# The convolution's bias moved from a GpSimd addition into ScalarE's last-tap product

## The chip, the cores and the metric

The kernel runs on one core of one Trainium2 chip. The metric is the device time in microseconds of one launch, the median of three runs.

## What is computed

x has 4 batches, 1024 steps and 512 features. A state-space block is added to it:

```
xr, gate = split(x @ W_in.T)                 # 1024 channels each
xr = xr + t_emb                              # per batch and channel
xc = silu(causal conv of 4 taps per channel(xr) + b_conv)
xn = layernorm(xc) * ln_g + ln_b
Bm, Cm, dt = split(xn @ W_xproj.T);  dt = tanh(dt @ W_dt.T + b_dt) * 0.01
Ad = 1 + dt * (-tanh(A_log));  Bd = Bm * min(norm(xn), 1)
h = clip(h * ad + bd * x_t, -10, 10);  y_t = sum over 16 states of c * h     # 1024 steps in order
out = x + ((y + D * xn) * silu(gate)) @ W_out.T
```

## The kernel before

Time is cut into 32 chunks of T = 32 steps; a chunk has TOK = 128 tokens (4 batches by 32 steps). Each of the five engines runs one program of its own, written out by hand, and they meet only at semaphores. In iteration k (from -3 to 32) the scan of chunk k runs, and beside it the front work of later chunks (input projection, convolution and silu for chunk k + 3; normalization for k + 2; states' inputs, gate and D * xn for k + 1) and the output of chunk k - 1. The inner iterations are a loop, the outer ones are written out. Iterations -3 to -1 have no scan, so their front work lies bare; products of the convolution are made in iterations -3 to 28.

**The scan.** VectorE does two instructions a step: L889 makes w = g * decay + input, with the input from one of four PSUM banks xb, and L894 clips it into g. TensorE fills the banks two steps at a time (bring_pair, L363). All else that TensorE does is put by hand at steps t of the iteration: t = 1 the transposes to tokens (to_tokens, L426, quad 0 into b_bank, quad 1 into a_bank), t = 5 to 8 the projection of quad 0 (XR0_AT) and t = 14, 15, 16, 18 that of quad 1 (XR1_AT), both by in_quad (L338) into b_bank, t = 11 and 21 to_channels (L447) of the two halves into a_bank, t = 17 select (L437), t = 23 to 27 and 28 to 31 the gate's two quads (L338 into a_bank and b_bank), L401 the output product, L378 the sum over states.

**The two shared banks.** a_bank and b_bank are PSUM banks through which one job after another goes. TensorE waits for a_free or b_free before it opens one for the next job (open_a, open_b), and ScalarE raises these once it has read the last. The order of jobs is fixed by A_... and B_... at the top.

**The convolution.** A quad is 4 blocks of 128 channels. ScalarE's tap_products (L610) multiplies each block by each of the 4 taps' weights: 16 ACTIVATEs of 128 x 128 (L617) from b_bank into taps[quad], then b_free. conv (L214), mostly on GpSimd, adds the four shifted products (L221, L224), copies the last 3 columns to the front as history (L225, taps_free) and adds conv_bias, the bias per channel and batch (L229); in three of the earliest cases VectorE does it. ScalarE's silu (L604) of the result into xc then frees cv, which both quads use, for the next conv. ScalarE's order in an iteration is: L575 and L661 to L673 copies, L678, y_sum of the chunk before, x_g, normalization L690, products of quad 0, parts, squares and norm (L644, L645, L698), times_d(0) (L631), L702 to L705 the decay, rows_out (L575), **products of quad 1, times_d(1)**, middle parts (L719), product_out (L591), silu(0), gates(0), silu(1), turned_out (L584, y_sum), u_turned (L736), gates(1) (L601). times_d makes D * xn from a_bank and frees it; gates(1) frees b_bank for to_tokens of the next iteration.

Of the kernel before, what the change touches and what calls it, by code (L numbers as in the profile page):

```python
# [7 lines left out]
ALU = mybir.AluOpType  # L8
ACT = mybir.ActivationFunctionType

P = 128
B, S, DM, DI, NS = 4, 1024, 512, 1024, 16
TAPS = 4
T = 32
NCH = S // T
TOK = B * T
# [15 lines left out]
HIST = TAPS - 1  # L32
# [18 lines left out]
def job_a(k, place):  # L51

    if isinstance(k, int):
        if k == -3:
            return 0
        if k == -2:
            return 1 + (A_TOK1, A_XT, A_UT).index(place)
        if k == NCH - 3:
            return 8 * k + 12 + (A_TOK1, A_XG, A_BK0, A_SEL, A_BK1, A_GATE0, A_UT).index(place)
        if k == NCH - 2:  # L60
            return 8 * k + 11 + (A_XG, A_BK0, A_SEL, A_BK1, A_GATE0).index(place)
    return k * 8 + (12 + place)


def job_b(k, place):

    if isinstance(k, int):
        if k == -3:
            return (B_XR0, B_XR1).index(place)
        if k == -2:  # L70
            return 2 + (B_TOK0, B_XR0, B_XR1).index(place)
        if k == NCH - 3:
            return 4 * k + 9 + (B_TOK0, B_GATE1).index(place)
        if k == NCH - 2:
            return 4 * k + 7
    return k * 4 + (9 + place)


def build(nc, x, vec, w_in, w_out, w_bc, w_dtx, w_dt, nvec, sel, ident, perm, mask, out):
    with ExitStack() as ctx:  # L80
        def sb(name, shape, dt=F32):
            return ctx.enter_context(nc.sbuf_tensor(name, shape, dt))

        def ps(name):
            return ctx.enter_context(nc.psum_tensor(name, [P, 512], F32))

        def sem(name):
            return ctx.enter_context(nc.semaphore(name))
# [7 lines left out]
        vec_s = sb("vec_s", [P, NT, V_ALL])  # L96
# [10 lines left out]
        conv_bias = sb("conv_bias", [P, NT, B])  # L107
# [8 lines left out]
        taps = [sb(f"taps{q}", [P, 4, TAPS, B, HIST + T]) for q in range(2)]  # L116
# [42 lines left out]
        b_bank = ps("b_bank")  # L159
# [14 lines left out]
        taps_free, conv_step, conv_done = ([sem(f"{n}{q}") for q in range(2)] for n in ("taps_free", "conv_step", "conv_done"))  # L174
# [13 lines left out]
        bias_step, bias_ready, cw_zero, uw_zero, a_made = (  # L188
            sem(n) for n in ("bias_step", "bias_ready", "cw_zero", "uw_zero", "a_made"))
# [16 lines left out]
        def at(k, which):  # L206

            return isinstance(k, int) and k == which

        def has(k, lo, hi):  # L210

            return lo <= k <= hi if isinstance(k, int) else True

        def conv(eng, total, c, quad):  # L214

            eng.wait_ge(b_free, job_b(c - 3, (B_XR0, B_XR1)[quad]) + 1)
            if has(c, 1, NCH):
                eng.wait_ge(silu_done, c * 2 + quad)
            tp, step, n = taps[quad], conv_step[quad], c * 4
            rows = total[:, :].rearrange("p (a b t) -> p a b t", a=4, b=B)  # L220
            eng.tensor_tensor(rows, tp[:, :, 0, :, 0:T], tp[:, :, 1, :, 1:1 + T], ALU.add).then_inc(step, 1)  # L221
            for tap in (2, 3):
                eng.wait_ge(step, n + (tap - 1))
                eng.tensor_tensor(rows, rows, tp[:, :, tap, :, tap:tap + T], ALU.add).then_inc(step, 1)  # L224
            eng.tensor_copy(tp[:, :, :, :, 0:HIST].rearrange("p a k b t -> p (a k b) t"),  # L225
                            tp[:, :, :, :, T:T + HIST].rearrange("p a k b t -> p (a k b) t")).then_inc(taps_free[quad], 1)
            eng.wait_ge(step, n + 3)
            flat = total[:, :].rearrange("p (a t) -> p a t", t=T)
            eng.tensor_tensor(flat, flat, conv_bias[:, 4 * quad:4 * quad + 4, :].rearrange("p a b -> p (a b)").unsqueeze(2)  # L229
                              .to_broadcast([P, 16, T]), ALU.add).then_inc(step, 1)  # L230
            eng.wait_ge(step, n + 4)
            eng.sem_inc(conv_done[quad], 1)  # L232

        block = ctx.enter_context(nc.Block())
# [88 lines left out]
        def _(pe):  # L323
# [10 lines left out]
            def in_quad(bank, full, src, quad, col0, s):  # L334

                jh = 4 * quad + s
                for c in range(KC):
                    mm = pe.matmul(bank[:, TOK * s:TOK * s + TOK],  # L338
                                   w_in_s[:, c, col0 + chan(jh):col0 + chan(jh) + P],
                                   src[:, c, :], start=(c == 0), stop=(c == KC - 1))  # L340
                if s == 3:
                    mm.then_inc(full, 1)
# [99 lines left out]
            def to_channels(k, np_, h):  # L442

                open_a(k, (A_BK0, A_BK1)[h])
                pe.wait_ge(x_ready, k * 2 + (3 + h))
                for j in range(4):
                    mm = pe.transpose(a_bank[:, P * j:P * j + P], x_tok[np_][h][:, P * j:P * j + P], order_s[:, :])  # L447
                mm.then_inc(a_full, 1)
# [8 lines left out]
            def one(k, kp):  # L457
                np_ = (kp + 1) % 2
                scan, back = has(k, 0, NCH - 1), has(k, 1, NCH)
                front1, front2a, front2b = has(k, -3, NCH - 4), has(k, -2, NCH - 3), has(k, -1, NCH - 2)  # L460
                for t in range(T):
                    if t % 2 == 0:
                        p = t // 2 + 1
# [46 lines left out]
                    if t in XR1_AT and front1:  # L510
# [1 line left out]
                        if s == 0:  # L512
                            open_b(k, B_XR1)
                        in_quad(b_bank, b_full, x_t, 1, 0, s)
                    if t == 21 and front2b:
                        to_channels(k, np_, 1)
                    if t == 19 and at(k, -3):
                        for jh in range(NT):
# [26 lines left out]
                    if t == 31 and front2a:  # L545
                        turn_u(k)

            chunks(pe, one)


        @block.scalar
        def _(act):
# [15 lines left out]
            def rows_out(k, grp):  # L568

                act.wait_ge(y_batch, k * SLOTS + 4 * (grp + 1))  # L570
                if grp == 1:
                    act.wait_ge(y_turned, k * 2 + 1)
                elif has(k, 1, NCH):
                    act.wait_ge(y_turned, k * 2)
                act.activation(y_row[:, :], y_ps[:, :], ACT.Copy).then_inc(y_rows, 1)  # L575
# [34 lines left out]
            def tap_products(k, quad, lo, hi):  # L610

                if lo == 0:
                    act.wait_ge(b_full, job_b(k, (B_XR0, B_XR1)[quad]) + 1)
                    act.wait_ge(taps_free[quad], k + 4)
                for d in range(lo, hi):
                    for tap in range(TAPS):
                        last = act.activation(taps[quad][:, d, tap, :, HIST:HIST + T],  # L617
                                              b_bank[:, TOK * d:TOK * d + TOK].rearrange("p (b t) -> p b t", b=B),
                                              ACT.Copy, scale=vec_s[:, 4 * quad + d, tap:tap + 1])
                if hi == 4:  # L620
                    last.then_inc(b_free, 1)

            def times_d(k, np_, h):

                act.wait_ge(a_full, job_a(k, (A_BK0, A_BK1)[h]) + 1)
                if has(k, 1, NCH):
                    act.wait_ge(y_summed, k * 2)
                else:
                    act.wait_ge(w_rows_full, 1)
                for j in range(4):  # L630
                    last = act.activation(d_xn[np_][:, 2 * j + h, :], a_bank[:, P * j:P * j + P], ACT.Copy,  # L631
                                          scale=vec_s[:, 2 * j + h, V_D:V_D + 1])
                last.then_inc(a_free, 1)
                if h == 1:
                    act.wait_ge(a_free, job_a(k, A_BK1) + 1)
                    act.sem_inc(dxn_ready, 1)
# [10 lines left out]
            def one(k, kp):  # L647
                np_ = (kp + 1) % 2
                scan, back = has(k, 0, NCH - 1), has(k, 1, NCH)
                front1, front2a, front2b = has(k, -3, NCH - 4), has(k, -2, NCH - 3), has(k, -1, NCH - 2)  # L650
# [35 lines left out]
                if front2a:  # L686
                    act.wait_ge(shift_ready, k + 3)
                    act.wait_ge(square_done, k * 2 + 6)
                    for h in range(2):
                        act.activation(x_tok[kp][h][:, :], x_tok[kp][h][:, :], ACT.Identity, bias=shift[:, :],  # L690
                                       scale=rstd[:, :]).then_inc(xhat_ready, 1)
                if front1:
                    tap_products(k, 0, 0, 4)
# [13 lines left out]
                    act.sem_inc(a_free, 1)  # L707
                if scan:
                    rows_out(k, 0)
                if front1:  # L710
                    tap_products(k, 1, 0, 4)
                if front2b:
                    times_d(k, np_, 1)
                if front2a:
                    for h in range(2):
                        act.wait_ge(rem_ready, k * 2 + (5 + h))
# [22 lines left out]
                if front2b:  # L739
                    gates(k, 1, np_)  # L740

            chunks(act, one)


# [302 lines left out]
```

## Time and profile before

| | |
|---|---|
| median of 3 runs | 1550.6 us (1549.4 to 1550.76) |
| profiled execution | 1553.0 us, its span 1551.2 us |
| busy: TensorE | 1456.5 us, 94% |
| busy: VectorE | 1371.9 us, 88% |
| busy: ScalarE | 978.9 us, 63% |
| busy: GpSimd | 910.9 us, 59% |
| mean granted TensorE clock | 0.965 of full |

A matmul's end is modelled in this profile, so a TensorE that is shown busy may still wait a little between its instructions. DMA moves 110 MB, on queues that are a third busy. The span has some 118 us ahead of the first scan step and 1408 us of scan.

### The profile page before, as it was taken

What the parts mean: (1) busy time and instruction counts of PE and PEld (TensorE: products, weight loads), DVE (VectorE), ACT (ScalarE), POOL (GpSimd) and SP (SyncE); (2) the same over time, 40 slices, a digit from 0 to 9 for tenths busy, and PEclk for the clock granted to TensorE, in tenths of its full rate; (3) what the DMA queues carried; (4) which work ended last, traced back from release to release, by engine and by line L of the source; (5) the groups of instructions that cost most, each with busy time, mean ns of one, the idle gap of its engine ahead of it and who ended that gap; (6) DMA issues with size and microseconds to landing.
All of it is one profiled execution on the core that took longest, in us unless ns stands there. A gap on an engine that the chain in (4) does not pass through costs nothing.

```text
span 1551.2 us, 31051 instructions
## 1 busy us (share of the span) xinstructions
PE 1456.5 (94%) x9824; PEld 887.2 (57%) x9824; DVE 1371.9 (88%) x2492; ACT 978.9 (63%) x2471; POOL 910.9 (59%) x793
## 2 busy tenths in 40 slices
PE   4568999999999999999999999999999999998884
PEld 4455665655556656555566665555665665554431
DVE  3218999999999999999999999999999999999993
ACT  3566666676776676766766766667667666675200
POOL 2235766666667666666677666666776666666211
PEclk8679999999999999999999999999999999999886
DMA  5113333333333333333333333233333333333300
GB/s 193 44 40 71 66 68 83 70 69 68 72 78 70 74 82 69 70 68 70 78 74 71 82 73 69 67 68 83 67 73 82 75 67 68 69 76 73 74 15 20
DMA packets 159936, 110.46 MB, mean 71 GB/s; under 512 B 74864, under 2 KB 142704, under 8 KB 159744
## 3 DMA queue, kind: packets, MB, share of 16 engines
q1 hardware_dynamic: 159872, 109.73, 31.9%
q8 instruction: 25, 0.41, 0.1%
q14 instruction: 39, 0.32, 0.1%
HBM read 32.10 MB, written 8.39 MB: 26 GB/s over the span
## 4 chain that ended last, share of the span: by engine, by line
DVE 81%; issue 9%; PE 5%; ACT 3%; POOL 1%; DMA 0%; SPq 0%; POOLq 0%; DVEq 0%; ACTq 0%
DVE w L889 43%; DVE g L894 34%; PE b_bank L338 2%; ACT taps L617 2%; DVE u L813 1%; PE o_ps L415 1%; DVE var L783 0%; DMA w_in_s<-w_in_d 0%; PE o_ps L526 0%; PE xb L363 0%; PE y_ps L378 0%; DVE bcd_part L799 0%; DVE var L787 0%; ACT xc L607 0%; DVE u_parts L819 0%
## 5 line engine op out<-in xcount | busy, mean ns | idle before, releaser
L889 DVE SCALAR_TENSOR_TENSOR w<-g,par,xb 128x512 f32<-128x512 f32 x1024 | 765.2, 747 | 50.0 <-PE xb L363 13.9
L894 DVE TENSOR_SCALAR g<-w 128x512 f32<-128x512 f32 x1024 | 551.2, 538 | 25.8
L338 PEld LDWEIGHTS b_bank<-x_t,w_in_s 128*128 128x128 f32 x2048 | 258.9, 198 | 89.2 <-issue 76.8
L617 ACT ACTIVATE taps<-b_bank,vec_s 128x128 f32<-128x128 f32 x1024 | 271.2, 413 | 48.2 <-PE b_bank L338 48.2
L338 PE MATMUL b_bank<-x_t,w_in_s 128*128 128x128 f32 x2048 | 285.2, 288 | 15.4 <-ACT taps L617 10.9
L378 PE MATMUL y_ps<-g,cw 128*32 128x512 f32 x2048 | 278.3, 616 | 5.3 <-DVE g L894 5.2
L401 PE MATMUL o_ps<-w_out_s,yg 128*128 128x512 f32 x512 | 276.3, 635 | 3.4 <-POOL yg L927 3.4
L221 POOL TENSOR_TENSOR cv<-taps 128x512 f32<-128x512 f32 x61 | 73.4, 1204 | 314.4 <-ACT xc L607 297.5
L363 PE MATMUL xb<-xs,uw 64*128 64x512 bf16 x1024 | 225.5, 437 | 19.5 <-DVE w L889 18.9
L363 PEld LDWEIGHTS xb<-xs,uw 64*128 64x128 bf16 x1024 | 73.1, 139 | 212.4 <-DVE w L889 101.4
L224 POOL TENSOR_TENSOR cv<-cv,taps 128x512 f32<-128x512 f32 x122 | 152.8, 1252 | 9.6
L919 POOL TENSOR_TENSOR y_sum<-y_sum,d_xn 128x512 f32<-128x512 f32 x64 | 87.8, 1372 | 116.2 <-ACT y_sum L584 116.2
L338 PEld LDWEIGHTS a_bank<-x_g,w_in_s 128*128 128x128 f32 x1024 | 122.7, 193 | 47.3 <-ACT d_xn L631 28.0
L338 PE MATMUL a_bank<-x_g,w_in_s 128*128 128x128 f32 x1024 | 140.5, 286 | 8.2 <-issue 5.0
L954 POOL TENSOR_TENSOR x_tok<-x_tok,g_row 128x512 f32<-128x512 f32 x64 | 93.4, 1459 | 88.1 <-ACT x_tok L690 88.1
L607 ACT ACTIVATE xc<-cv 128x512 f32<-128x512 f32 x61 | 69.3, 1136 | 98.2 <-POOLq L232 97.9
L338 PE MATMUL b_bank<-x_g,w_in_s 128*128 128x128 f32 x1024 | 131.2, 281 | 0.0
L338 PEld LDWEIGHTS b_bank<-x_g,w_in_s 128*128 128x128 f32 x1024 | 119.1, 191 | 14.3 <-issue 14.3
L401 PEld LDWEIGHTS o_ps<-w_out_s,yg 128*128 128x128 f32 x512 | 81.6, 193 | 61.8 <-issue 58.1
L927 POOL TENSOR_TENSOR yg<-y_sum,gate 128x512 f32<-128x512 f32 x64 | 84.4, 1318 | 10.8 <-ACTq L664 7.7
L962 POOL TENSOR_TENSOR rem<-x_tok,parts 128x512 f32<-128x512 f32 x64 | 81.9, 1300 | 12.1 <-POOL cv L229 7.2
L378 PEld LDWEIGHTS y_ps<-g,cw 128*32 128x32 f32 x2048 | 40.5, 108 | 84.5 <-issue 56.5
(105 smaller groups left out, 1650.4 us busy)
## 6 DMA issues: line engine op xcount, KB each, us to landing
xs<-parts SPq DMA_DIRECT2D x512, 128.0 KB
x_in<-x_d SPq DMA_DIRECT2D x32, 256.0 KB
x_gin<-x_d SPq DMA_DIRECT2D x32, 256.0 KB
uw<-u_turned SPq DMA_DIRECT2D x512, 4.0 KB
x_res<-x_d SPq DMA_DIRECT2D x32, 256.0 KB
out_d<-o_sb SPq DMA_DIRECT2D x32, 256.0 KB
w_in_s<-w_in_d SPq DMA_DIRECT2D x4, 512.0 KB, 7.5
w_in_s<-w_in_d SPq DMA_DIRECT2D x1, 2048.0 KB, 10.9
```

Source lines behind the costliest of these rows:

```text
L224: eng.tensor_tensor(rows, rows, tp[:, :, tap, :, tap:tap + T], ALU.add).then_inc(step, 1)
L338: mm = pe.matmul(bank[:, TOK * s:TOK * s + TOK], w_in_s[:, c, col0 + chan(jh):col0 + chan(jh) + P], src[:, c, :], start=(c == 0), stop=(c ...
L363: mm = pe.matmul(xb[(2 * p + r) % XB][:, :], uw[kp][64 * r:64 * r + 64, :, p], xs[kp][64 * r:64 * r + 64, p, :], start=True, stop=True)
L378: mm = pe.matmul(y_ps[32 * c:32 * c + 32, :], cw[grp][:, 32 * s:32 * s + 32], g[:, t % RING, :], start=(r == 0), stop=(r == 3), tile_posit ...
L401: mm = pe.matmul(o_ps[:, :], yg[:, B * jh:B * jh + B, :], w_out_s[:, jh, :], start=(jh == 0), stop=(jh == NT - 1))
L617: last = act.activation(taps[quad][:, d, tap, :, HIST:HIST + T], b_bank[:, TOK * d:TOK * d + TOK].rearrange("p (b t) -> p b t", b=B), ACT. ...
L889: dve.scalar_tensor_tensor(out=w[:, :], in0=g[:, (t - 1) % RING, :], scalar=par[kp][:, 0, t:t + 1], in1=xb[t % XB][:, :], op0=ALU.mult, op ...
L894: dve.tensor_scalar(g[:, t % RING, :], w[:, :], LIM, -LIM, ALU.min, ALU.max).then_inc(clipped, 1)
L919: pool.tensor_tensor(y_sum[:, :, :], y_sum[:, :, :], d_xn[kp][:, :, :].rearrange("p a (b t) -> p (a b) t", t=T)[:, :, sl], ALU.add).then_i ...
L927: pool.tensor_tensor(yg[:, :, sl], y_sum[:, :, :], gate[kp][:, :, :].rearrange("p a (b t) -> p (a b) t", t=T)[:, :, sl], ALU.mult).then_in ...
L954: pool.tensor_tensor(x_tok[kp][h][:, :], x_tok[kp][h][:, :], g_row[:, h, :], ALU.mult).then_inc(ln_step, 1)
L962: pool.tensor_tensor(rem[h][:, :], x_tok[kp][h][:, :], parts[h][:, 0, :], ALU.subtract).then_inc(rem_ready, 1)
```

## The change

conv loses its last addition and the step count goes from 4 to 3 per call. In tap_products the last tap's product is made batch by batch: 4 ACTIVATEs of 128 x 32 with the tap's weight as scale and conv_bias as bias, function Identity, in place of one of 128 x 128 with Copy and a scale alone. A quad so has 12 + 16 = 28 ACTIVATEs instead of 16. GpSimd has two TENSOR_TENSORs less per iteration. ScalarE makes times_d(1) ahead of the products of quad 1, not behind them, and TensorE transposes its input at t = 19 and not 21. The first product waits for bias_ready.

```diff
@@ conv
-            tp, step, n = taps[quad], conv_step[quad], c * 4
+            tp, step, n = taps[quad], conv_step[quad], c * 3
...
             eng.wait_ge(step, n + 3)
-            flat = total[:, :].rearrange("p (a t) -> p a t", t=T)
-            eng.tensor_tensor(flat, flat, conv_bias[:, 4 * quad:4 * quad + 4, :].rearrange("p a b -> p (a b)").unsqueeze(2)
-                              .to_broadcast([P, 16, T]), ALU.add).then_inc(step, 1)
-            eng.wait_ge(step, n + 4)
             eng.sem_inc(conv_done[quad], 1)
@@ TensorE
-                    if t == 21 and front2b:
+                    if t == 19 and front2b:
                         to_channels(k, np_, 1)
@@ tap_products
                 if lo == 0:
+                    if at(k, -3) and quad == 0:
+                        act.wait_ge(bias_ready, 1)
...
-                    for tap in range(TAPS):
-                        last = act.activation(taps[quad][:, d, tap, :, HIST:HIST + T],
-                                              b_bank[:, TOK * d:TOK * d + TOK].rearrange("p (b t) -> p b t", b=B),
-                                              ACT.Copy, scale=vec_s[:, 4 * quad + d, tap:tap + 1])
+                    for tap in range(HIST):
+                        act.activation(taps[quad][:, d, tap, :, HIST:HIST + T],
+                                       b_bank[:, TOK * d:TOK * d + TOK].rearrange("p (b t) -> p b t", b=B),
+                                       ACT.Copy, scale=vec_s[:, 4 * quad + d, tap:tap + 1])
+                    for b in range(B):
+                        last = act.activation(taps[quad][:, d, HIST, b, HIST:HIST + T],
+                                              b_bank[:, TOK * d + T * b:TOK * d + T * b + T], ACT.Identity,
+                                              scale=vec_s[:, 4 * quad + d, HIST:HIST + 1],
+                                              bias=conv_bias[:, 4 * quad + d, b:b + 1])
@@ ScalarE, one iteration
+                if front2b:
+                    times_d(k, np_, 1)
                 if front1:
                     tap_products(k, 1, 0, 4)
-                if front2b:
-                    times_d(k, np_, 1)
```

## Rows read from the trace of the kernel before

**Rows 1.** The page's chain that ended last, shares of the span by engine.

```profile
...
DVE 81%; issue 9%; PE 5%; ACT 3%; POOL 1%; DMA 0%; SPq 0%; POOLq 0%; DVEq 0%; ACTq 0%
...
```

**Rows 2.** Windows: stretch, length, busy us of each engine (instructions), clock, DMA share, GB/s.

```profile
...
166.00:1400.00 1234.00, 1231.63 (x8513) 746.05 (x8510) 1180.43 (x2099) 849.62 (x2152) 804.14 (x697) 1.00 0.34 73
...
```

**Rows 3.** Timeline of TensorE: start us, us, engine, line, operation, tiles, shapes, count.

```profile
...
166.27 0.66 PE L426 MATMUL b_bank<-ident_s,xc 128*128 128x128 f32 x4
...
740.86 0.65 PE L426 MATMUL b_bank<-ident_s,xc 128*128 128x128 f32 x4
...
```

**Rows 4.** Timeline of VectorE, the first step of u in chunks 1, 3 and 13.

```profile
...
190.12 0.45 DVE L813 SCALAR_TENSOR_TENSOR u<-norm,bcd 128x16 f32<-128x16 f32 x1
...
277.44 0.45 DVE L813 SCALAR_TENSOR_TENSOR u<-norm,bcd 128x16 f32<-128x16 f32 x1
...
719.53 0.45 DVE L813 SCALAR_TENSOR_TENSOR u<-norm,bcd 128x16 f32<-128x16 f32 x1
...
```

**Rows 5.** Timeline of ScalarE in chunk 13, [idle before <- what ended it].

```profile
...
707.88 4.22 ACT L617 ACTIVATE taps<-b_bank,vec_s 128x128 f32<-128x128 f32 x16
...
722.01 4.25 ACT L617 ACTIVATE taps<-b_bank,vec_s 128x128 f32<-128x128 f32 x16 [1.04 <-PE b_bank L338]
726.03 1.26 ACT L631 ACTIVATE d_xn<-a_bank,vec_s 128x128 f32<-128x128 f32 x4
727.47 1.15 ACT L719 ACTIVATE parts<-rem 128x512 bf16<-128x512 f32 x2 [0.17 <-ACT d_xn L631]
728.52 0.58 ACT L591 ACTIVATE o_sb<-o_ps 128x512 f32<-128x512 f32 x1
...
737.01 1.14 ACT L607 ACTIVATE xc<-cv 128x512 f32<-128x512 f32 x1 [3.06 <-POOLq L232]
737.94 0.64 ACT L584 ACTIVATE y_sum<-o_ps 128x512 f32<-128x512 f32 x1
739.62 0.28 ACT L736 ACTIVATE u_turned<-a_bank 128x128 bf16<-128x128 f32 x1 [1.04 <-PE a_bank L454]
740.13 0.60 ACT L601 ACTIVATE gate<-b_bank 128x512 f32<-128x512 f32 x1 [0.23 <-ACT u_turned L736]
...
```

**Rows 6.** Timeline of ScalarE in chunk 13, instructions that bound the new product's interval.

```profile
...
706.45 1.52 ACT L690 ACTIVATE x_tok<-x_tok,shift,rstd 128x512 f32<-128x512 f32 x2 [1.33 <-DVE shift L793]
...
719.76 0.29 ACT L702 ACTIVATE th<-a_bank,nvec_s 128x32 f32<-128x32 f32 x1 [2.75 <-PE a_bank L437]
719.95 0.19 ACT L703 ACTIVATE par<-a_bank 128x32 f32<-128x32 f32 x1
720.08 0.32 ACT L705 ACTIVATE par<-th,neg_a 128x32 f32<-128x32 f32 x1
...
```

**Rows 7.** Timeline of TensorE in chunk 13.

```profile
...
706.58 1.16 PE L338 MATMUL b_bank<-x_t,w_in_s 128*128 128x128 f32 x8
...
714.17 1.16 PE L338 MATMUL b_bank<-x_t,w_in_s 128*128 128x128 f32 x8
...
722.77 0.43 PE L363 MATMUL xb<-xs,uw 64*128 64x512 bf16 x2
...
725.19 0.66 PE L447 MATMUL a_bank<-order_s,x_tok 128*128 128x128 f32 x4
...
726.14 1.12 PE L401 MATMUL o_ps<-w_out_s,yg 128*128 128x512 f32 x2
727.35 1.16 PE L338 MATMUL a_bank<-x_g,w_in_s 128*128 128x128 f32 x8
...
```

**Rows 8.** Timeline of GpSimd in chunk 13, the convolution of quad 1.

```profile
...
731.62 1.11 POOL L221 TENSOR_TENSOR cv<-taps 128x512 f32<-128x512 f32 x1 [9.74 <-ACT xc L607]
...
735.88 1.05 POOL L229 TENSOR_TENSOR cv<-cv,conv_bias 128x512 f32<-128x512 f32 x1
...
```

**Rows 9.** Timeline of VectorE in chunk 13, a clip alone and one beside GpSimd.

```profile
...
731.14 0.43 DVE L894 TENSOR_SCALAR g<-w 128x512 f32<-128x512 f32 x1
...
736.50 0.71 DVE L894 TENSOR_SCALAR g<-w 128x512 f32<-128x512 f32 x1
...
```


## Prediction

> **What bounds the kernel now.** I read the chain that ended last first [rows 1]: 81% of it is VectorE (DVE). Read alone, that says that whatever frees VectorE makes the kernel faster. The second view checks it: from 166 to 1400 us TensorE (PE) is busy 1231.63 of 1234 us at a granted clock of 1.00, VectorE 1180 [rows 2]. So I compared the pace of both. TensorE's first transpose of a chunk comes at 166.27 and, 13 chunks on, at 740.86: 44.20 us per chunk [rows 3]. VectorE's u of each chunk comes at 190.12 and two chunks later at 277.44, 43.66 us per chunk; the next ten take (719.53 - 277.44) / 10 = 44.21 [rows 4]. VectorE could run half a microsecond faster than TensorE for two chunks, until it had used up its lag, and has kept TensorE's pace since. **TensorE's instruction stream sets the pace**, with VectorE close behind. Hence the rule for what follows: a wait that TensorE gets is added to the chunk, 28 times over, and a stall that only VectorE or GpSimd (POOL) loses is worth nothing.
>
> Where does TensorE meet ScalarE (ACT)? It may not write b_bank for quad 1 (t = 14) before ScalarE's 16 products of quad 0 have read it; it may not start the gate in a_bank (t = 23) before times_d(1) has read that; and it may not transpose into b_bank at t = 1 before gates(1) has read it. Now the first is free: ScalarE starts its products at 707.88 and is through after 4.22, at 712.1 [rows 5], and TensorE comes at 714.17 [rows 7]. The second costs a little: the last output product starts at 726.14, takes 1.12 and the gate starts at 727.35 [rows 7], so 0.1 to 0.25, I take 0.2. The third is nearly tight: gates(1) ends at 740.13 + 0.60 = 740.73 [rows 5], the transpose starts at 740.86 [rows 3].
>
> **The new products.** Products start (726.03 - 722.01) / 16 = 0.25 us apart [rows 5]. A group loses 4 of them and gets 16 of 32 columns, which read a scale and a bias per partition. No row has one of these. From below: the tanh, 32 columns from PSUM with one such operand, is followed after 719.95 - 719.76 = 0.19 [rows 6]; a second operand that costs nothing would leave 0.19. From above: the normalization reads both operands, and its two instructions of 512 columns come (707.88 - 706.45) / 2 = 0.72 apart; the mid parts, as wide and with none, (728.52 - 727.47) / 2 = 0.53 [rows 5, 6]. Both operands together cost 0.19 there; on top of the 32-column copy without any, 720.08 - 719.95 = 0.13 [rows 6], that is 0.32. The tanh's one operand added 0.06, so twice that would be 0.25. I take 0.27, between 0.25 and 0.32 and nearer to the row that also reads PSUM. A group then takes 12 x 0.25 + 16 x 0.27 = 7.3 us in place of 4.0: **+3.3**, between +2.0 (at 0.19) and +4.1 (at 0.32).
>
> The Trainium skill (ScalarE: Activation LUTs, What ACT_TABLE_LOAD costs) gives 186 ns + 0.833 per column, 93 ns for each operand per partition, and an overlap of 93 ns between neighbours. By it the 32-column product would come every 0.306 us, and the sum below would end 35 us later; its figure for a 128-column product, 0.293, is above the 0.25 of the trace [rows 5].
>
> **First meeting, t = 14.** Products of quad 0 start at 707.88, right behind the normalization and just behind TensorE's last block of that quad (706.58 + 1.16) [rows 5, 7], so they can't start earlier. End: 707.88 + 7.32, plus 0.1 for the tail of the last, plus 0.05 to TensorE = 715.35. TensorE wants the bank at 714.17: **a new wait of 1.2 us**. GpSimd's convolution of quad 0 starts 3.3 later too, but its silu comes much later. What ScalarE has behind the products (the bf16 part, squares, norm, times_d(0)) is in time for VectorE's u, 719.53 [rows 4].
>
> **Second meeting, t = 1.** The diff puts times_d(1) ahead of the products of quad 1, and to make that possible its transpose from t = 21 to t = 19. On TensorE that only changes places: 0.6 us of work at 722.77 instead of 725.19 [rows 7]. On ScalarE the products no longer start at 722.01 but when times_d(1) is done: transpose 722.77 + 0.59, products' start 0.06 + (727.47 - 726.03) = 1.5 later [rows 5], 724.86; their end, 7.32 later, 732.18. There the mid part starts, which now starts at 727.47: **4.7 late**. The mid parts, the output copy, the table load and silu(0) follow without idle time, so GpSimd's convolution of quad 1, waiting for silu(0) to free cv, also starts 4.7 later than 731.62 [rows 8]. Here the removed addition pays: it runs at 735.88 for 1.05 [rows 8], between the last tap's addition and silu(1) at 737.01. Without it silu(1) is earlier by 1.05 to 1.5 (the history copy needn't be waited for), I take 1.2. Silu(1): 737.01 + 4.7 - 1.2 = 740.5. Then y_sum 0.93 later [rows 5], u_turned 0.5 behind that (now it waits 1.04 for TensorE, this slack is gone), gates(1) another 0.5 [rows 5], and 0.6 for it: 743.1. TensorE, without the 0.2 at the gate, would be at its transpose at 740.86 - 0.2 = 740.66 (the first wait of 1.2 shifts both sides alike): **a second new wait of 2.4 us**. Inside it disappears a wait of about a microsecond at t = 27, where the output copy, also 4.7 late, frees o_ps.
>
> **Third meeting, t = 23.** times_d(1) is done before the gate: -0.2.
>
> Sum per chunk: 1.2 + 2.4 - 0.2 = **+3.4 us**, chunk 47.6. For chunks 1 to 28: 28 x 3.4 = 96.
>
> What else: two additions of 1.05 us leave GpSimd per chunk. Next to such an addition a clip of VectorE takes 0.71 instead of 0.43 [rows 9], so VectorE wins 2 x 0.28 per chunk. I cost that at nothing: TensorE's pace covers it, and will by 4 us more. ScalarE's first wait, for the bias vector, ends before TensorE's first blocks; nothing. No DMA is moved and none is late: SP's part lists wait for values that are needed a chunk later.
>
> **Before the scan** there is no cover. TensorE stands still for the products of a quad, and the silus for products and convolution. Five groups of products lie on that path (both quads of the second and third chunk, quad 0 of the first): 5 x 3.3 = 16.5. Off go three bias additions, 1.2 + 1.2 + 0.7 (the last is VectorE's own), and the new order adds some 0.2 in the third: +13.6. Chunk 0 still waits for both groups, 6.6, and gives back the addition and its longer gate wait, about 2.4: +4.2. Together **+18**. The three chunks behind have no products: 0.
>
> Total 96 + 18 = +114 us. The profiled execution took 1553.0 (span 1551.2), which gives 1667; against the median of 1550.6 it is **1664**, 7% slower.
>
> **Rivals.**
> *A. Cheap second operand*: products every 0.19. Then +0.0 at t = 14, +1.2 at t = 1, -0.2: 28 x 1.0 + 9 = +37, 1587. For it: the tanh's 0.19. Against: what one operand costs. Chance 0.12.
> *B. VectorE is the bound, and its relief is the effect* (the other side: faster). Place: the clip beside GpSimd's bias additions; price 2 x 0.28 x 29 = 16 us, 1534. It decides if VectorE, not TensorE, waits for nobody, and if a product came every 0.12 us or less, so that both new waits vanish. For it: the chain, and 0.71 against 0.43 [rows 1, 9]. Against: VectorE's own faster chunks 1 and 2, and the tanh's 0.19. The Trainium skill (SBUF — State Buffer, Who interferes with whom) says that VectorE's two-port operations and GpSimd exclude each other for a whole instruction; the clip of 0.71 beside an addition of 1.05 agrees with a delay, though not of the full length. Chance 0.06.
> *C. A dear operand*: the 32-column products hang together worse than the long ones, 0.32 or more; +1.6 per chunk more than forecast, 28 x 1.6 + 5 = 50, 1714 and up. For it: the normalization's 0.19 for both. Against: the tanh's 0.06 for one. Chance 0.08. (Copy also becomes Identity; the normalization, Identity too, runs without a table load of its own, so I give none to the products.)
> *D. Slack that I overlook* hides all but the start: within 0.2%, or up to 30 us slower, 1551 to 1580. Chance 0.08, of which 0.03 is within 0.2%.
>
> **How the numbers follow.** The forecast has 0.66. Its own range comes from the product's interval, 0.25 to 0.31 with 10 us for each 0.01 (32 x 0.01 x 28, and the start), and from the 0.15 to 0.3 per chunk by which the convolution's end is unsure: 1637 to 1710. Down it is extended to rival A, up it stops short of C: 1587 to 1710. About 0.2% (3.1 us) is what a measurement can tell from no change. Faster: B, 0.06. Same: 0.03. Slower: the rest, 0.91.
>
> **What would show it.** Right: TensorE's first transposes 47.6 apart; TensorE idle before L338 at t = 14 (for the products, 1.2 per chunk) and before L426 (for the gate), VectorE's step L889 waiting for the pair of L363; group of products 7.3 long; clips shorter. Wrong: a product interval outside 0.25 to 0.31 (then the two waits move by 16 times the difference each); TensorE without idle time and 44.2 per chunk; a table load before the products of quad 1; VectorE's clips shorter and the chunk shorter with them.

## The result and the profile after

The changed kernel takes 1665.8 us (median of 4 runs, 1663.9 to 1666.8) against 1550.7: ratio 1.074, interval 1.072 to 1.076. It is slower by 7%, close to the forecast of 1664.

The page after. Busy time by engine, then the granted clock in 40 slices, then the chain that ended last:

```profile
span 1663.9 us, 31731 instructions
...
PE 1458.7 (88%) x9824; PEld 898.4 (54%) x9824; DVE 1361.3 (82%) x2489; ACT 1177.5 (71%) x3239; POOL 840.9 (51%) x732
...
PEclk8768999999999999999999999999999999999986
...
ACT 41%; PE 25%; DVE 18%; issue 8%; POOL 7%; DMA 0%; ACTq 0%; SPq 0%; POOLq 0%; DVEq 0%
```

VectorE had 81% of the chain [rows 1]; now ScalarE has the most. TensorE does the same work in the same time (1458.7 us, 1456.5 before) but is spread over 113 us more. In the steady stretch, with the columns of [rows 2]:

```profile
233.00:1503.00 1270.00, 1179.68 (x8176) 722.46 (x8177) 1120.57 (x2014) 983.17 (x2721) 712.72 (x616) 1.00 0.31 68
```

TensorE is idle for 90 of 1270 us, 3.4 us per chunk, where it was idle for 2.4 of 1234. TensorE's timeline in chunks 12 and 13 shows where:

```profile
745.14 0.63 PE L390 MATMUL o_ps<-perm_s,y_row 128*128 128x128 f32 x4 [1.04 <-ACT o_sb L587]
...
754.09 0.65 PE L422 MATMUL b_bank<-ident_s,xc 128*128 128x128 f32 x4 [1.21 <-ACT gate L597]
...
772.85 1.16 PE L334 MATMUL b_bank<-x_t,w_in_s 128*128 128x128 f32 x8 [1.16 <-ACT taps L619]
...
784.67 1.12 PE L397 MATMUL o_ps<-w_out_s,yg 128*128 128x512 f32 x2
785.63 1.05 PE L334 MATMUL a_bank<-x_g,w_in_s 128*128 128x128 f32 x8
...
792.53 0.63 PE L390 MATMUL o_ps<-perm_s,y_row 128*128 128x128 f32 x4 [1.04 <-ACT o_sb L587]
```

Three waits, each released by ScalarE: 1.16 at t = 14 for the products of quad 0, 1.04 at t = 27 for the output copy, 1.21 at t = 1 for gates(1). The gate at t = 23 follows its output product after 0.96 instead of 1.21 [rows 7]. ScalarE in the same chunk:

```profile
751.38 1.16 ACT L603 ACTIVATE xc<-cv 128x512 f32<-128x512 f32 x1 [3.52 <-POOLq L228]
...
752.85 0.27 ACT L739 ACTIVATE u_turned<-a_bank 128x128 bf16<-128x128 f32 x1
753.36 0.60 ACT L597 ACTIVATE gate<-b_bank 128x512 f32<-128x512 f32 x1 [0.24 <-ACT u_turned L739]
...
765.32 0.86 ACT L615 ACTIVATE taps<-b_bank,vec_s 128x128 f32<-128x128 f32 x3
766.07 1.18 ACT L619 ACTIVATE taps<-b_bank,conv_bias,vec_s 128x32 f32<-128x32 f32 x4
767.12 0.91 ACT L615 ACTIVATE taps<-b_bank,vec_s 128x128 f32<-128x128 f32 x3
...
772.51 0.80 ACT L647 ACTIVATE parts<-x_tok 128x512 bf16<-128x512 f32 x1
...
783.36 0.88 ACT L615 ACTIVATE taps<-b_bank,vec_s 128x128 f32<-128x128 f32 x3 [0.23 <-ACT d_xn L634]
...
790.55 1.34 ACT L722 ACTIVATE parts<-rem 128x512 bf16<-128x512 f32 x2
```

Four short products take (767.12 - 766.07) / 4 = 0.262 us each, and a group 772.51 - 765.32 = 7.19, where it was 4.0 [rows 5]. u_turned now follows y_sum at once: the microsecond in which it waited for TensorE is gone. On GpSimd the convolution of quad 1 starts at 747.51, and silu(1) follows at 751.38, 3.9 later; before, 5.4 [rows 5, 8].

```profile
747.51 1.11 POOL L221 TENSOR_TENSOR cv<-taps 128x512 f32<-128x512 f32 x1 [14.33 <-ACT xc L603]
```

### The profile page after: what moved, and what is told of

Its sections match the earlier page's. It is cut to its first block, busy times and chain, and to the rows that moved or that the text cites. A ratio compares the mean times of both kernels' runs of the same rounds, so it can differ in the third digit from the quotient of the medians.

```text
span 1663.9 us, 31731 instructions
## 1 busy us (share of the span) xinstructions
PE 1458.7 (88%) x9824; PEld 898.4 (54%) x9824; DVE 1361.3 (82%) x2489; ACT 1177.5 (71%) x3239; POOL 840.9 (51%) x732
## 4 chain that ended last, share of the span: by engine, by line
ACT 41%; PE 25%; DVE 18%; issue 8%; POOL 7%; DMA 0%; ACTq 0%; SPq 0%; POOLq 0%; DVEq 0%
ACT taps L619 17%; ACT taps L615 11%; PE b_bank L334 10%; DVE w L892 8%; DVE g L897 8%; PE o_ps L397 5%; POOL cv L224 5%; PE xb L359 3%; ACT xc L603 2%; ACT L603 2%; PE y_ps L374 2%; POOL cv L221 2%; ACT d_xn L634 2%; ACT parts L722 2%; ACT x_tok L693 1%
## 5 line engine op out<-in xcount | busy, mean ns | idle before, releaser
L897 DVE TENSOR_SCALAR g<-w 128x512 f32<-128x512 f32 x1024 | 540.8, 528 | 25.8
L619 ACT ACTIVATE taps<-b_bank,conv_bias,vec_s 128x32 f32<-128x32 f32 x1024 | 324.5, 472 | 0.0
L615 ACT ACTIVATE taps<-b_bank,vec_s 128x128 f32<-128x128 f32 x768 | 241.8, 436 | 25.7 <-PE b_bank L334 19.1
L334 PE MATMUL a_bank<-x_g,w_in_s 128*128 128x128 f32 x1024 | 136.1, 281 | 1.3 <-issue 1.3
L634 ACT ACTIVATE d_xn<-a_bank,vec_s 128x128 f32<-128x128 f32 x256 | 72.4, 364 | 79.3 <-PE a_bank L443 79.3
L922 POOL TENSOR_TENSOR y_sum<-y_sum,d_xn 128x512 f32<-128x512 f32 x64 | 82.1, 1282 | 88.0 <-ACT y_sum L580 88.0
```

What stands on the lines that cost most here:

```text
L334: mm = pe.matmul(bank[:, TOK * s:TOK * s + TOK], w_in_s[:, c, col0 + chan(jh):col0 + chan(jh) + P], src[:, c, :], start=(c == 0), stop=(c ...
L615: act.activation(taps[quad][:, d, tap, :, HIST:HIST + T], b_bank[:, TOK * d:TOK * d + TOK].rearrange("p (b t) -> p b t", b=B), ACT.Copy, s ...
L619: last = act.activation(taps[quad][:, d, HIST, b, HIST:HIST + T], b_bank[:, TOK * d + T * b:TOK * d + T * b + T], ACT.Identity, scale=vec_ ...
L897: dve.tensor_scalar(g[:, t % RING, :], w[:, :], LIM, -LIM, ALU.min, ALU.max).then_inc(clipped, 1)
```

## Where the 113 us are

By TensorE's first transposes of chunks: that of chunk 1 came at 166.27 and comes at 182.63, +16.4. Chunk 1 takes 50.3, not 44.1, +6.1. The 27 chunks behind it take (1511.89 - 232.89) / 27 = 47.37 each instead of 44.20, +85.6. What is left of the span behind them takes 152.0 instead of 147.4, +4.6. Rows of the changed kernel:

```profile
182.63 0.65 PE L422 MATMUL b_bank<-ident_s,xc 128*128 128x128 f32 x4 [2.84 <-ACT gate L597]
...
232.89 0.66 PE L422 MATMUL b_bank<-ident_s,xc 128*128 128x128 f32 x4 [1.13 <-ACT gate L597]
...
1511.89 0.66 PE L422 MATMUL b_bank<-ident_s,xc 128*128 128x128 f32 x4 [1.13 <-ACT gate L597]
```

## Experiments

Ratios are to the kernel before on the same chip, with their 95% interval. "Chunk" is the distance of TensorE's first transposes in the steady stretch of the profile.

### GpSimd's relief alone

bias_left_out, the kernel before:

```diff
-            eng.tensor_tensor(flat, flat, conv_bias[...], ALU.add).then_inc(step, 1)
-            eng.wait_ge(step, n + 4)
```

> The kernel before without the convolution's bias addition on GpSimd and VectorE, and with nothing in its place (the bias is left out of the result). Theory (TensorE's stream sets the pace): GpSimd's relief is hidden in the scan, chunks stay at 44.1 to 44.2 us although VectorE's clips get shorter; only the start gains, three additions on its path, 3 us. 1546 to 1549 us, ratio 0.997 to 0.999. Rival (VectorE sets the pace): 0.57 us per chunk less, 1532 to 1536 us, ratio 0.989.

Measured: 1547.3 us, ratio 0.998 (0.996 to 0.999), chunk 44.2. VectorE as the bound is refuted: GpSimd's two additions per chunk are worth nothing in the scan. In the profiled execution TensorE's first transpose of chunk 1 comes at 164.2 instead of 166.3, and the stretch behind the last product is as long as before (147.4): the gain lies at the start, 2 us in that execution and 4 in the medians.

### The order alone, and a better one

order_only is the kernel before with the new order, as in the diff of the change. order_split has times_d in the middle of the products; its edit, cut to the lines that matter:

```diff
-                    if t == 21 and front2b:
+                    if t == 19 and front2b:
                         to_channels(k, np_, 1)
...
                 if front1:
-                    tap_products(k, 1, 0, 4)
+                    tap_products(k, 1, 0, 2)
                 if front2b:
                     times_d(k, np_, 1)
+                if front1:
+                    tap_products(k, 1, 2, 4)
```

> The kernel before with the new order alone: times_d(1) ahead of the products of quad 1, its transposes at t = 19; products and bias addition as they were. Theory: the gate's wait of 0.2 us goes, but the products of quad 1 are through 1.4 us later, 1.0 of which was slack, so TensorE's transposes at t = 1 wait 0.3 to 0.4 us: chunk 44.3, 28 x 0.15 = 4 us slower, 1551 to 1558 us. Rival (there is slack enough in ScalarE's chain): the gate's wait goes and nothing comes, 28 x 0.2 = 6 us faster, 1545 us.

> The kernel before with the transposes of half 1 at t = 19 and times_d(1) between the second and the third block of the products of quad 1. Theory: times_d(1) is done 2 us earlier, so the gate's wait of 0.2 us goes, and the chain behind the products is not a bit later: chunk 43.98 us, the 28 chunks gain 6 us, the start 0 to 3 us: 1541 to 1546 us, ratio 0.994 to 0.997. Rival (VectorE is the bound as well): no change, 1550 us.

order_only: 1563.4 us, 1.009 (1.007 to 1.011), chunk 44.4, TensorE idle 0.7 us per chunk at t = 1. The direction holds, but the time is above the 1551 to 1558 that I expected: the wait is twice as long, and the stretch behind the last product takes 2.7 us more. order_split: 1547.7, 0.996 (0.994 to 0.998), chunk 43.70 and TensorE with no idle time; in total a little above the 1541 to 1546 expected. The chunk is shorter by 0.5 and not by 0.2: some of the wait at t = 23 was hidden by the modelled ends of the matmuls, or the new place of the transposes suits TensorE; which of the two, no run separates. So I take 43.7 as the floor from which the waits of the changed kernel count. Of the 14 us that 28 chunks gain, 3 went in chunk 0 and before it, and 6 behind the last product. order_split_late uses the split only from chunk 1 on (its lines as they differ from order_split's, the rest left out):

```diff
+                cut = 2 if has(k, 1, NCH) else 4
...
-                    if t == 19 and front2b:
+                    if t == (19 if has(k, 1, NCH) else 21) and front2b:
```

> order_split, but with the old order up to chunk 0 and the split one only from chunk 1. order_split gained 14 us in 28 chunks and gave back 3 at the start and 6 in the last chunks. Theory: the 3 us at the start come back, 1541 to 1546 us, ratio 0.994 to 0.997 and a little under order_split. Rival (those 3 us were jitter of the first transfers): the same as order_split, 1545 to 1548.

1543.4 us, 0.994 (0.992 to 0.995): the first transpose of chunk 1 is back at 166.3, and this correct version is faster than both kernels, with the lowest ratio of all correct ones, though its interval touches order_split's. The 6 us behind the last product stay lost (153.8 from the first transpose of chunk 29 to the end of the span; 147.4 in the kernel before), as 4.6 are in the changed kernel; the next part reads why.

### The stretch behind the last product

Without a projection to make, TensorE has idle time there, and VectorE has hardly any. The changed kernel:

```profile
1557.00:1606.00 49.00, 38.57 (x230) 17.74 (x230) 46.40 (x74) 8.09 (x20) 9.88 (x9) 0.93 0.24 53
```

VectorE is busy 46.4 of 49 us, TensorE 38.6: here VectorE sets the pace, and its clips beside GpSimd count. How long such a clip takes depends on which of the two starts first. The same addition of GpSimd in the kernel before and in the changed one, each with VectorE's clip:

```profile
1438.39 0.43 DVE L894 TENSOR_SCALAR g<-w 128x512 f32<-128x512 f32 x1
...
1438.40 1.55 POOL L919 TENSOR_TENSOR y_sum<-y_sum,d_xn 128x512 f32<-128x512 f32 x1 [2.35 <-ACT y_sum L584]
```

```profile
1547.29 1.47 DVE L897 TENSOR_SCALAR g<-w 128x512 f32<-128x512 f32 x1
...
1547.20 1.27 POOL L922 TENSOR_TENSOR y_sum<-y_sum,d_xn 128x512 f32<-128x512 f32 x1 [5.98 <-ACT y_sum L580]
```

Behind the last product 7 clips take 1.28 us or more in the changed kernel and 2 in the kernel before; all clips there together take 9.8 and 6.3 us more than 0.43 each. That is 3.5 of the 4.6 us. The other traces go with it: 9.9 us in order_split_late, whose stretch is 6.4 longer, and 5.9 in old_order (below), which has the transposes at t = 21 again and is only 1.6 longer. No run was made to move the clips alone.

### What of the product is dear

one_product, the changed kernel with one instruction per block; no_bias_operand, with four, but without the bias:

```diff
@@ one_product
-                    for b in range(B):
-                        last = act.activation(taps[quad][:, d, HIST, b, HIST:HIST + T], ...)
+                    last = act.activation(taps[quad][:, d, HIST, :, HIST:HIST + T], ..., ACT.Identity,
+                                          scale=vec_s[:, 4 * quad + d, HIST:HIST + 1], bias=conv_bias[:, 4 * quad + d, 0:1])
@@ no_bias_operand
                         last = act.activation(...,
-                                              ACT.Identity, scale=vec_s[:, 4 * quad + d, HIST:HIST + 1],
-                                              bias=conv_bias[:, 4 * quad + d, b:b + 1])
+                                              ACT.Copy, scale=vec_s[:, 4 * quad + d, HIST:HIST + 1])
```

> The changed kernel, but with the last tap's product and bias as one instruction of 128 columns per block, with the bias of batch 0 for all four batches (so the batch's own bias is left out). Theory: what costs is that 4 instructions became 16, not Identity nor the bias operand: such a product comes every 0.33 to 0.35 us, a group takes 4.4 us, no wait at t = 14, none at t = 1, chunk 44.0: 1541 to 1549 us. Rival (Identity or the bias operand is what is slow, or the new order): 1600 us or more.

> The changed kernel with the 32-column products by Copy and the tap's weight alone, with no bias operand (the bias is left out). Theory: the second operand is what lifts a product's interval from the tanh's 0.19 to 0.262 us; without it a group takes 3.0 + 16 x 0.19 = 6.0 us, 1.2 us less: no wait at t = 14, 1.1 us at t = 27 and t = 1 together, chunk 44.9 to 45.1: 1580 to 1592 us. Rival (a short product costs the same with and without the bias operand): 1665 us.

one_product: 1542.8 us, 0.995 (0.993 to 0.997), chunk 43.70, such a product every 0.343 us. One instruction of 128 columns with Identity and the bias operand, the new order and GpSimd's relief together are no loss: the loss needs the 16 short instructions in place of 4. no_bias_operand: 1579.0, 1.017 (1.016 to 1.019), chunk 44.7, no wait at t = 14 and one of 1.0 at t = 1. Its short products (Copy with a scale alone, the bias left out):

```profile
769.54 0.82 ACT L619 ACTIVATE taps<-b_bank,vec_s 128x32 f32<-128x32 f32 x4
770.22 0.92 ACT L615 ACTIVATE taps<-b_bank,vec_s 128x128 f32<-128x128 f32 x3
```

One comes every (770.22 - 769.54) / 4 = 0.17 us. The bias operand (with Identity in Copy's place, which no run separates) therefore costs 0.09 per instruction, 1.5 per group of 16. Of the changed kernel's 115 us, the larger number of instructions alone costs 28 (this run above the kernel before), and the operand on each of them the rest, since only with it the group outgrows the slack at t = 14. The Trainium skill (ScalarE: Activation LUTs, What ACT_TABLE_LOAD costs) has 93 ns for such an operand, with which this agrees; the estimate by its formula for the whole interval, 0.306, is above the 0.262 measured.

### The new order in the changed kernel

old_order, the changed kernel with the order of before:

```diff
-                if front2b:
-                    times_d(k, np_, 1)
                 if front1:
                     tap_products(k, 1, 0, 4)
+                if front2b:
+                    times_d(k, np_, 1)
...
-                    if t == 19 and front2b:
+                    if t == 21 and front2b:
```

> The changed kernel with the old order: products of quad 1 ahead of times_d(1), its transposes at t = 21. Theory: the wait at t = 14 stays 1.17 us; the gate at t = 23 now waits for times_d(1), which ends 3.2 us later, 3.2 to 3.4 us; the waits at t = 27 and t = 1 go, since TensorE has already been held up by as much. Chunk 44.0 + 1.2 + 3.3 = 48.5 us against 47.4 of the changed kernel, 28 x 1.1 = 32 us slower than it: 1690 to 1705 us. Rival (the new order did harm): 1640 us or less.

Measured: 1771.3 us, 1.142 (1.139 to 1.145), 105 us above the changed kernel instead of 32. The waits came as expected, but the chunk is 51.2, not 48.5. TensorE's waits, and windows of the same chunk:

```profile
770.52 1.16 PE L334 MATMUL b_bank<-x_t,w_in_s 128*128 128x128 f32 x8 [1.18 <-ACT taps L619]
786.97 2.08 PE L334 MATMUL a_bank<-x_g,w_in_s 128*128 128x128 f32 x8 [3.36 <-ACT d_xn L634]
```

```profile
765.00:785.00 20.00, 17.43 (x107) 8.43 (x105) 18.78 (x34) 18.18 (x63) 10.18 (x10) 1.00 0.26 61
785.00:796.00 11.00, 9.03 (x50) 6.43 (x50) 5.30 (x8) 6.52 (x15) 4.62 (x5) 0.69 0.05 17
786.00:788.00 2.00, 1.03 (x5) 1.03 (x6) 0.00 (x0) 1.83 (x6) 0.00 (x0) 0.50 0.13 42
```

The third column from the right is the granted clock: 1.00 (2.4 GHz) before the wait of 3.36 us and 0.50 (1.2 GHz) behind it. The first block of the gate takes 2.08 there, 1.05 in the changed kernel. TensorE's busy time in a chunk grows with it, and that is the missing 2.7 us per chunk.

### GpSimd's addition put back

add_back_q0 and add_back_q1, the changed kernel with the addition in one quad; add_quarter_q1, with 128 of its 512 columns. The edit of add_back_q1, cut:

```diff
             eng.wait_ge(step, n + 3)
+            if quad == 1:
+                eng.tensor_tensor(flat, flat, conv_bias[...], ALU.add).then_inc(step, 1)
+                eng.wait_ge(step, n + 4)
             eng.sem_inc(conv_done[quad], 1)
```

> The changed kernel with GpSimd's bias addition put back for quad 0 only (its bias is then counted twice). Theory: the result is used 15 us later, so in the scan it costs nothing; at most 1 or 2 us at the start: 1664 to 1669 us. Rival (contention): 0.28 us per chunk, 1674 us; the same as with quad 1 put back if GpSimd's busy time is what counts.

> The changed kernel with GpSimd's bias addition put back for quad 1 only (its bias is then counted twice). Theory: that addition stands in the chain from the products of quad 1 to the transposes at t = 1, so its 1.05 to 1.4 us come back in full: 28 x 1.2 = 34 us slower than the changed kernel, 1693 to 1705 us. Rival (contention on VectorE's clips is what an addition costs): 0.28 us per chunk, 1674 us.

add_back_q0: 1665.1 us, 1.075 (1.071 to 1.078), chunk 47.4: nothing, as expected. add_back_q1: 1801.7, 1.163 (1.159 to 1.167), 136 us more, chunk 50.4 to 53.4. The same instruction costs nothing in one quad and over four times its 1.05 us in the other. The wait at t = 1 grew from 1.2 to 2.7, which is 42 us in 28 chunks where I had expected 34; the rest came with the clock again, granted at 0.90 to 0.97 over a chunk.

> The changed kernel with GpSimd's bias addition put back for a quarter of quad 1 (128 of 512 columns, whose bias then counts twice): 0.4 to 0.6 us on the chain ahead of the transposes at t = 1, whose wait grows from 1.2 to 1.6 or 1.8 us. Theory, revised by the full addition: a wait costs its own length until TensorE's clock falls behind it, which it did behind a wait of 2.7 us and not behind one of 1.2: here it holds at 1.00 and the kernel takes 28 x 0.5 = 14 us more than the changed one, 1677 to 1683 us. Rival (any longer wait brings the clock down): 1740 us or more.

Measured: 1766.1 us, 1.138 (1.136 to 1.140), chunk 51.2. My expectation was wrong, and the time is the rival's. The addition takes 0.4 us, but silu(1) (at 792.12) also waits for the history copy ahead of it, so it starts 4.7 us behind the convolution instead of 3.9, and TensorE's wait is 2.06 instead of 1.21:

```profile
787.38 1.11 POOL L221 TENSOR_TENSOR cv<-taps 128x512 f32<-128x512 f32 x1 [14.90 <-ACT xc L608]
...
791.10 0.58 POOL L225 COPY taps<-taps 128x192 f32<-128x192 f32 x1
791.64 0.39 POOL L230 TENSOR_TENSOR cv<-cv,conv_bias 128x128 f32<-128x128 f32 x1
...
792.12 1.13 ACT L608 ACTIVATE xc<-cv 128x512 f32<-128x512 f32 x1 [4.39 <-POOLq L233]
```

```profile
785.00 0.63 PE L395 MATMUL o_ps<-perm_s,y_row 128*128 128x128 f32 x4 [1.04 <-ACT o_sb L592]
794.81 0.65 PE L427 MATMUL b_bank<-ident_s,xc 128*128 128x128 f32 x4 [2.06 <-ACT gate L602]
```

```profile
784.00:794.00 10.00, 7.75 (x59) 4.91 (x59) 8.16 (x13) 5.41 (x8) 6.21 (x7) 1.00 0.22 48
794.00:805.00 11.00, 10.19 (x54) 7.33 (x54) 6.12 (x13) 6.31 (x13) 6.17 (x6) 0.69 0.56 108
```

Behind this wait of 2.06 the clock falls; behind the changed kernel's 1.21 in the same place it doesn't. The length of the wait alone does not decide it, though. In the same run chunks 2 and 3 open with waits of nearly the same length and keep the full clock (48.1 and 48.2 us), and only from chunk 4 on does it fall every time (51.1 to 51.3). The waits, then the windows from the start of chunks 2, 3 and 4:

```profile
237.16 0.66 PE L427 MATMUL b_bank<-ident_s,xc 128*128 128x128 f32 x4 [1.98 <-ACT gate L602]
...
285.30 0.65 PE L427 MATMUL b_bank<-ident_s,xc 128*128 128x128 f32 x4 [2.05 <-ACT gate L602]
...
333.52 0.65 PE L427 MATMUL b_bank<-ident_s,xc 128*128 128x128 f32 x4 [2.07 <-ACT gate L602]
```

```profile
237.00:245.00 8.00, 7.84 (x60) 5.70 (x61) 6.24 (x14) 5.80 (x13) 5.88 (x6) 1.00 0.56 109
285.00:293.00 8.00, 7.70 (x59) 5.57 (x60) 6.10 (x14) 5.86 (x13) 5.82 (x6) 1.00 0.57 109
333.00:341.00 8.00, 7.48 (x40) 6.00 (x44) 4.41 (x11) 4.92 (x11) 4.74 (x5) 0.63 0.56 106
```

The 0.8 us of wait account for 23 of the 100 us above the changed kernel, the clock for the rest. What else than the wait decides whether it falls, no run shows; a wait 0.85 us longer than the changed kernel's was enough for it in 25 of the 27 chunks from chunk 2 on.

### Half the products

half_dose makes the short products in blocks 0 and 1 of a quad only (blocks 2 and 3 have one product of 128 columns and no bias):

```diff
+                    if d < 2:
                         for b in range(B):
                             last = act.activation(taps[quad][:, d, HIST, b, HIST:HIST + T], ...)
+                    else:
+                        last = act.activation(taps[quad][:, d, HIST, :, HIST:HIST + T], ..., ACT.Copy, scale=...)
```

> The changed kernel with the batchwise product in 2 of the 4 blocks of a quad (in the other 2 the bias is left out, one product of 128 columns). Theory: a group grows by 1.6 us and not by 3.2. At t = 14 the slack was 2.0 us, so no wait there; at t = 27 none; at t = 1 2.24 - 1.6 = 0.6 to 0.7 us. Chunk 44.6 to 44.7 us: 1565 to 1575 us. Rival (ScalarE's added work counts in proportion): half of 115 us, 1608 us.

Measured: 1711.1 us, 1.106 (1.101 to 1.111), where I expected 1565 to 1575: less work and slower than the whole change. Chunks take 44.5 and 56 in turn. ScalarE in a long one:

```profile
755.37 0.60 ACT L597 ACTIVATE gate<-b_bank 128x512 f32<-128x512 f32 x1 [0.24 <-ACT u_turned L744]
761.73 0.60 ACT L571 ACTIVATE y_row<-y_ps 128x512 f32<-128x512 f32 x1 [5.76 <-issue]
762.22 0.59 ACT L669 ACTIVATE x_tok<-b_bank 128x512 f32<-128x512 f32 x1
762.70 0.60 ACT L669 ACTIVATE x_tok<-a_bank 128x512 f32<-128x512 f32 x1
768.57 0.63 ACT L675 ACTIVATE rem<-x_tok 128x512 f32<-128x512 f32 x1 [5.26 <-issue]
```

and its page's instruction queue:

```profile
q14 instruction: 95, 0.78, 0.2%
```

where the changed kernel has 41 packets and the one before 39. Two stops of over 5 us at the head of the loop's body, with no releaser, in 11 turns of the loop, and 54 packets of instructions more: ScalarE seems to wait for its own code. The test is half_dose with longer code:

```diff
                 if front1:
+                    for n in range(12):
+                        act.activation(pad[:, n:n + 1], eps[:, :], ACT.Copy)
                     silu(k + 3, 1, w if at(k, -3) else cv)
```

> half_dose with 12 one-column copies into a scratch tile added on ScalarE ahead of silu(1), where it sits idle for 3 us; ScalarE then has as many instructions as in the changed kernel. (Half of the bias is left out, as there.) Revised theory: half_dose's extra 140 us are ScalarE standing still for its own instructions twice every second chunk, a matter of where its loop lies and how long it is, and not of the products; with another length this goes, and more instructions make it faster: 1560 to 1580 us, chunk 44.4 to 44.8. Rival (the products of mixed form do it): 1700 us or more.

Measured: 1574.0 us, 1.014 (1.013 to 1.016), chunk 44.5, no such stop. Twelve instructions more made it 137 us faster, and the instruction queue is back at 41 packets. So the products as such don't make the stops; the length or the layout of ScalarE's code does. That ScalarE waits for its code is the reading that fits the packets, not shown by itself, and which lengths stop it was not tried. With the stops gone, half of the short products cost 22 us and all of them 115: the loss is not in proportion, since 1.6 us per group fits the slack at t = 14 and 3.2 doesn't.

## Why the prediction was right

**What sets the pace: right up to the last product.** bias_left_out and add_back_q0 move GpSimd's work and hardly the time; every wait of TensorE's moved it. Behind the last product VectorE sets the pace, and there the rule that its stalls are worth nothing does not hold.

**The product: right in size.** 0.262 us against 0.27, a group +3.2 against +3.3. no_bias_operand splits the step: 0.17 with one operand, a little under the 0.19 that I read from the tanh, and 0.09 for the second. Rival A, a second operand for nothing, falls with it, and so does C.

**The two new waits: right, the sum slightly high.** 1.16 at t = 14 (1.2), and 1.04 + 1.21 at t = 27 and t = 1 (2.4 together). The removed addition gave silu(1) 1.5 us and not 1.2: the upper end of what I allowed. The new order took 0.5 from TensorE's chunk and not 0.2. Idle time adds up to 3.4 from a floor of 43.7, which would be 47.1; the 47.4 measured has 0.3 more, in time in which TensorE is shown busy, and no run says why. Net +3.2 where the forecast has +3.4, and 86 us for 27 chunks.

**The start: +16.4 against +18**, right within the same errors.

**Two terms were missing.** Chunk 1 costs 3 us more than the others: TensorE waited 2.84 us for gates(1) at 182.63, and its clock fell.

```profile
176.00:183.00 7.00, 4.16 (x36) 2.87 (x35) 6.58 (x11) 3.15 (x6) 6.70 (x7) 1.00 0.48 97
183.00:191.00 8.00, 8.00 (x43) 5.85 (x41) 4.98 (x11) 4.72 (x12) 3.25 (x4) 0.57 0.57 110
```

And the stretch behind the last product, costed at 0 because it has no products, took 4.6 more, 3.5 of it in VectorE's clips beside GpSimd. The two make up for what the steady chunks and the start were forecast too high; the total, 113 against 114, is nearer than its terms, and that is luck.

**What the forecast left out altogether** is the clock. It took each wait at its own length. That held only since the clock stayed at 1.00 behind the changed kernel's steady waits of up to 1.2 us; with an addition of 0.4 us more on the same chain the same reasoning would have missed by some 85 us, as my expectation of add_quarter_q1 did.

## What to carry to other kernels

The engine with the largest share of the chain need not set the pace: compare the period of a landmark on each engine over the first and the later iterations, count any wait of the one that paces as lost, and look again at the ends of the run, where another engine may pace. Splitting an instruction to use a per-partition operand costs nearly as much per piece as for the whole (here 0.26 us for 32 columns against 0.34 for 128), so count instructions before columns. Before moving work off an engine, look at who waits for its result: the same addition was worth nothing in quad 0 and over a microsecond per chunk in quad 1.

## What the hardware showed unasked

TensorE's clock makes the cost of a wait uneven: behind the changed kernel's steady waits of 1.2 us it stayed at 1.00, behind 2.06, 2.84 and 3.36 us it was granted at 0.50 to 0.69 in the windows above, which cost some 3 us each time, and behind 1.98 and 2.05 us in one run it stayed at 1.00. A clip of VectorE that started 0.09 us behind an addition of GpSimd took 1.47 us instead of 0.43, and one that started 0.01 us ahead of it took 0.43 while the addition took 1.55 instead of 1.27; the 0.71 beside an addition from which the prediction read a short delay [rows 9] is a clip that started 0.62 us into it. And ScalarE stood for 5.8 and 5.3 us without a releaser in a loop whose code had one length, and not at all with 12 instructions more.
